# Order of semaphore waits in a fused attention and mixture kernel, with the making of one head's v weights split over three steps

**Profile.** The page is one execution under the profiler, slowest core; times in us unless marked ns, Lnnn a source line. Parts: engine busy times, 40 slices in busy tenths (PEclk is TensorE's granted clock), DMA queues, the critical chain, the costliest instruction groups (busy, mean ns, idle before and its releaser), DMA issues.

```text
span 1638.1 us, 37768 instructions
## 1 busy us (share of the span) xinstructions
PE 1605.0 (98%) x14878; PEld 892.8 (54%) x14878; DVE 1399.9 (85%) x2176; ACT 1252.8 (76%) x2158; POOL 1132.7 (69%) x942
## 2 busy tenths in 40 slices
PE   9989999999999999999999999999999999899999
PEld 8845555555555555555555555555555555566665
DVE  5868888888888888888888888888888888878887
ACT  3458888888888888888888888888888888532222
POOL 1077778877787778777877787778777787633332
PEclk9999999999999999999999999999999999999999
DMA  8401000001000100010001000100000002022221
GB/s 306 138 4 38 11 24 2 27 14 34 1 28 14 34 1 28 14 34 2 27 15 33 2 27 14 34 2 27 14 1 28 25 7 86 27 71 85 78 78 52
DMA packets 32317, 60.83 MB, mean 37 GB/s; under 512 B 11512, under 2 KB 14392, under 8 KB 31888
## 3 DMA queue, kind: packets, MB, share of 16 engines
q1 hardware_dynamic: 32144, 58.42, 10.9%
HBM read 47.46 MB, written 10.95 MB: 36 GB/s over the span
## 4 chain that ended last, share of the span: by engine, by line
PE 66%; DVE 16%; POOL 6%; issue 5%; ACT 1%; DVEq 0%; POOLq 0%
PE banks L840 17%; PE banks L755 16%; PE banks L780 10%; DVE q_sin L1129 9%; PE banks L769 5%; PE banks L896 5%; DVE accT L1192 4%; PE banks L799 4%; PE banks L825 3%; DVE pT L1178 2%; PE banks L939 2%; PE banks L881 2%; POOL q_f L1400 2%; PE banks L867 1%; POOL k_f L1385 1%
## 5 line engine op out<-in xcount | busy, mean ns | idle before, releaser
L755 PE MATMUL banks<-hT,w_q 128*128 128x512 f16 x2048 | 547.1, 380 | 8.5 <-DVE q_sin L1129 4.8
L1523 ACT ACTIVATE banks<-banks,ratios 128x512 f32<-128x512 f32 x768 | 503.4, 664 | 61.8 <-PE banks L755 53.1
L840 PE MATMUL banks<-o_hl,w_o 128*128 128x512 f16 x2048 | 545.2, 380 | 3.2 <-ACT banks L1533 1.5
L1533 ACT ACTIVATE banks<-banks,ratios 128x512 f32<-128x512 f32 x768 | 481.8, 660 | 43.5 <-PE banks L840 40.7
L1400 POOL TENSOR_TENSOR q_f<-q_f,q_sin 128x1024 f32<-128x1024 f32 x128 | 301.5, 2356 | 78.4 <-DVE q_sin L1129 78.4
L840 PEld LDWEIGHTS banks<-o_hl,w_o 128*128 128x128 f16 x2048 | 180.8, 98 | 262.5 <-issue 35.4
L1129 DVE TENSOR_TENSOR q_sin<-banks,rope_q 64x1024 f32<-64x1024 f32 x256 | 312.7, 1222 | 8.2 <-POOL q_f L1400 2.6
L755 PEld LDWEIGHTS banks<-hT,w_q 128*128 128x128 f16 x2048 | 189.1, 98 | 237.1 <-ACT banks L1523 34.2
L780 PE MATMUL banks<-w_v,hT 128*128 128x128 f16 x3072 | 194.2, 220 | 0.0
L1120 DVE TENSOR_SCALAR banks<-banks,ratios 128x512 f32<-128x512 f32 x192 | 145.2, 756 | 54.4 <-PE banks L769 54.4
L780 PEld LDWEIGHTS banks<-w_v,hT 128*128 128x128 f16 x3072 | 178.3, 98 | 22.0 <-issue 0.5
(11 more groups left out here) (131 smaller groups left out, 1955.9 us busy)
## 6 DMA issues: line engine op xcount, KB each, us to landing
codes<-in_codes SPq DMA_DIRECT2D x40, 512.0 KB, 3.6
accT<-in_xT SPq DMA_DIRECT2D x16, 512.0 KB, 9.9
hT<-in_x SPq DMA_DIRECT2D x32, 256.0 KB, 2.8
out<-codes SPq DMA_DIRECT2D x31, 256.0 KB, 2.0
v_s<-in_v_scales SPq DMA_DIRECT2D x8, 256.0 KB, 4.5
hT<-aggb_rows SPq DMA_DIRECT2D x1, 2048.0 KB, 7.1
f_src<-in_base_T SPq DMA_DIRECT2D x4, 256.0 KB, 9.5
base_rows<-f_hl SPq DMA_DIRECT2D x4, 256.0 KB, 3.2
```

What stands on the lines that cost most here:

```text
L755: mm = pe.matmul(banks[:, tile], w.q[:, n[2], kt * RF * HD + tile * HD:kt * RF * HD + (tile + 1) * HD], hT[:, n[1], kt, hp], start=kt == 0 ...
L840: mm = pe.matmul(o_bank(tile), w.o[:, p[2], h * D + tile * P:h * D + (tile + 1) * P], o_hl[:, op, h], start=h == 0 and op == 0, stop=op == ...
L1523: act.activation(banks[:, tile], banks[:, tile], ACT.Copy, scale=w.ratios[:, n[0], tile, kt:kt + 1]).then_inc(q_scaled[tile], 1)
L1533: act.activation(o_bank(tile), o_bank(tile), ACT.Copy, scale=w.ratios[:, p[0], RF + tile, h:h + 1]).then_inc(o_scaled[tile], 1)
```

**Timings so far.**

| what | value |
| --- | --- |
| median of the timed runs | 1638.66 us |
| span of the profiled execution | 1638.1 us |
| PE (TensorE matmul) busy | 1605.0 us, 98% |
| PEld (TensorE weight load) busy | 892.8 us, 54% |
| DVE busy | 1399.9 us, 85% |
| ACT busy | 1252.8 us, 76% |
| POOL busy | 1132.7 us, 69% |
| TensorE clock, 806 to 1000 us | 1.00 of full speed |
| chain that ended last | PE 66%, DVE 16%, POOL 6%, issue 5%, ACT 1% |

**Task.**

```python
def _dequant(codes, scales):
    w = codes.astype(jnp.float32) - 8.0
    return w * jnp.repeat(scales, GS, axis=0)
...
q = _rope((hidden_states @ _dequant(q_codes, q_scales)) as heads)
k = _rope((hidden_states @ _dequant(k_codes, k_scales)) as heads)
v = (hidden_states @ _dequant(v_codes, v_scales)) as heads
k, v = each repeated 4 times
scores = jnp.einsum('bhqd,bhkd->bhqk', q, k) * scale + mask[None, None]
attn = jax.nn.softmax(scores, axis=-1)
out = jnp.einsum('bhqk,bhkd->bhqd', attn, v)
return out @ _dequant(o_codes, o_scales)
...
x = x + attention(convolution(x, cond_128, ...))
x = x + ffn(mixing(x, cond_128, ...))
```

**Change tried.** The order of all work on every engine stays. `make_v` becomes three pieces: the scaled codes (`make_f`) go to chunk 0, the product with the scales and its 16-bit copy (`make_v_high`) stay in chunk 1, and the rest after rounding (`make_v_low`) goes to chunk 2 ahead of the q piece. On TensorE, VectorE and POOL, waits that another wait in the same list already implies are removed, and where several waits stand before one instruction some are put in another order.

```diff
--- before.py
+++ after.py
@@ -127,15 +127,19 @@
         self.wait_piece(pool, g, 0)
         pool.tensor_scalar(self.k[:, g % 2], self.codes[:, 0, 0:KT * HD], -8.0, 1.0, ALU.add, ALU.mult)
 
-    def make_v(self, pool, g):
+    def make_f(self, pool, g):
+        pool.tensor_scalar(self.f[:], self.codes[:, 0, KT * HD:], -8.0, WSCALE, ALU.add, ALU.mult).then_inc(self.piece_done, 1)
+
+    def make_v_high(self, pool, g):
         pool.wait_ge(self.v_s_loaded, 16 * (g + 1))
-        pool.tensor_scalar(self.f[:], self.codes[:, 0, KT * HD:], -8.0, WSCALE, ALU.add, ALU.mult).then_inc(self.step, 1)
-        pool.wait_ge(self.step, 3 * g + 1)
+        pool.wait_ge(self.piece_done, PIECES * g + 1)
         pool.tensor_tensor(self.f[:], self.f[:], self.v_s[:], ALU.mult).then_inc(self.step, 1)
-        pool.wait_ge(self.step, 3 * g + 2)
+        pool.wait_ge(self.step, 2 * g + 1)
         pool.tensor_copy(self.v[:, g % 2, 0], self.f[:]).then_inc(self.step, 1)
-        pool.wait_ge(self.step, 3 * g + 3)
-        pool.tensor_tensor(self.v[:, g % 2, 1], self.f[:], self.v[:, g % 2, 0], ALU.subtract).then_inc(self.piece_done, 1)
+
+    def make_v_low(self, pool, g):
+        pool.wait_ge(self.step, 2 * g + 2)
+        return pool.tensor_tensor(self.v[:, g % 2, 1], self.f[:], self.v[:, g % 2, 0], ALU.subtract)
 
     def make_qo(self, pool, g, j):
 
@@ -503,7 +507,9 @@
     @block.gpsimd
     def _(pool):
         w.make_k(pool, 0)
-        w.make_v(pool, 0)
+        w.make_f(pool, 0)
+        w.make_v_high(pool, 0)
+        w.make_v_low(pool, 0)
         for j in range(1, PIECES):
             w.make_qo(pool, 0, j)
         pool.wait_ge(scale_step, 3)
@@ -744,10 +750,10 @@
             else:
                 if n[1] == 0 and n[0]:
                     pe.wait_ge(w_ready, n[0])
-                if at(n):
-
+                if at(n) and tile in (0, 3):
+
+                    pe.wait_ge(q_sin_done[tile // 2], at(n))
                     pe.wait_ge(q_cos_done[tile // 2], at(n))
-                    pe.wait_ge(q_sin_done[tile // 2], at(n))
                 if tile == 1 and at(n) >= 2:
 
                     pe.wait_ge(out_ready[3], at(n) - 1)
@@ -788,7 +794,6 @@
             for pair in range(2):
                 pe.wait_ge(q_ready[pair], at(i) + 1)
             if at(i):
-                pe.wait_ge(sc_read, at(i))
                 pe.wait_ge(mask_written, at(i))
             if at(i) == 0:
                 pe.matmul(s_bank, w.ident_b[:], w.mask_b[:].rearrange("p n s -> p (n s)"), start=True, stop=False,
@@ -803,17 +808,15 @@
         def values(p, blocks):
 
             if blocks[0] == 0:
+                if at(p):
+
+                    pe.wait_ge(acc_added[3], at(p))
+                    pe.wait_ge(acc_added[2], at(p))
                 pe.wait_ge(p_ready, at(p) + 1)
                 pe.wait_ge(v_ready, at(p) + 1)
-                pe.wait_ge(sc_read, at(p) + 1)
                 if p != LAST:
 
-                    pe.wait_ge(q_cos_done[0], at(p) + 2)
                     pe.wait_ge(q_sin_done[0], at(p) + 2)
-                if at(p):
-
-                    for tile in (2, 3):
-                        pe.wait_ge(acc_added[tile], at(p))
             else:
 
                 for b in range(2):
@@ -831,8 +834,9 @@
             if h:
                 pe.wait_ge(o_scaled[tile], 3 * at(p) + h)
             else:
-                for b in range(TB):
-                    pe.wait_ge(out_ready[b], at(p) + 1)
+                if tile == 0:
+                    for b in (0, 2, 1, 3):
+                        pe.wait_ge(out_ready[b], at(p) + 1)
                 if tile >= 2:
 
                     pe.wait_ge(acc_added[tile - 2], at(p) + 1)
@@ -1122,13 +1126,13 @@
         def turn(n, pair, which, src, dst):
 
             n_parts = src.stop - src.start
-            for tile in (2 * pair, 2 * pair + 1):
-                dve.wait_ge(q_psum[tile], KT * at(n) + KT)
             t = w.rope_q[src, n[2], which, 2 * pair:2 * pair + 2].unsqueeze(2).broadcast_to([n_parts, 2, CHUNK // S, S])
             q = banks[src, 2 * pair:2 * pair + 2].rearrange("p t (b s) -> p t b s", s=S)
             return dve.tensor_tensor(dst.rearrange("p t (b s) -> p t b s", s=S), q, t, ALU.mult)
 
         def turn_cos(n, pair):
+            for tile in (0, 1) if pair == 0 else (3, 2):
+                dve.wait_ge(q_psum[tile], KT * at(n) + KT)
             if n[1] == 0 and n[0]:
                 dve.wait_ge(w_ready, n[0])
             if at(n):
@@ -1136,9 +1140,6 @@
             turn(n, pair, 0, slice(0, P), q_f[:, 2 * pair:2 * pair + 2]).then_inc(q_cos_done[pair], 1)
 
         def turn_sin(n, pair):
-            if n[1] == 0 and n[0]:
-                dve.wait_ge(w_ready, n[0])
-
             if pair or at(n):
                 dve.wait_ge(q_ready[1 - pair], at(n) + pair)
             for h in range(2):
@@ -1378,7 +1379,6 @@
             if at(n):
 
                 pool.wait_ge(k_ready, at(n))
-
             pool.wait_ge(q_ready[0], at(n) + 1)
             for h in range(2):
                 src = slice(64 * (1 - h), 64 * (2 - h))
@@ -1394,7 +1394,6 @@
             pool.tensor_tensor(k_f[:, 0], k_f[:, 0], k_f[:, 1], ALU.add).then_inc(k_ready, 1)
 
         def add_q(n, pair):
-            pool.wait_ge(q_cos_done[pair], at(n) + 1)
             pool.wait_ge(q_sin_done[pair], at(n) + 1)
             q = q_f[:, 2 * pair:2 * pair + 2]
             pool.tensor_tensor(q, q, q_sin[:], ALU.add).then_inc(q_ready[pair], 1)
@@ -1413,16 +1412,14 @@
             pool.wait_ge(probs_T, at(i) + 1)
             if at(i):
 
-                for b in range(TB):
-                    pool.wait_ge(pv_psum[b], at(i))
+                pool.wait_ge(pv_psum[TB - 1], at(i))
             pool.tensor_copy(pT_hl[:, 0], pT[:]).then_inc(p_hi, 1)
 
         def v_high(n):
             pool.wait_ge(v_moved, at(n) + 1)
             if at(n) >= 2:
 
-                for b in range(TB):
-                    pool.wait_ge(pv_psum[b], at(n) - 1)
+                pool.wait_ge(pv_psum[TB - 1], at(n) - 1)
             pool.tensor_copy(v_hl[:, n[1] % 2, 0], v_f[:]).then_inc(v_hi, 1)
 
         def v_low(n):
@@ -1451,9 +1448,12 @@
                     pool.wait_ge(v_psum, CHUNKS * g)
                 if ch == 0:
                     w.make_k(pool, g + 1)
+                    w.make_f(pool, g + 1)
                 else:
-                    w.make_v(pool, g + 1)
+                    w.make_v_high(pool, g + 1)
             elif ch < 6:
+                if ch == 2:
+                    w.make_v_low(pool, g + 1)
                 if ch == 2 and g:
                     for tile in range(RF):
                         pool.wait_ge(q_psum[tile], KT * CHUNKS * g)
```

**Predicted.** The prediction took TensorE, running almost without gaps at 20.73 us a step, as the bound, leaving longer steps and short waits to win: 1638.7 - 3.3 (v weights) - 2 (waits) = 1633.4 us, range 1627.5 to 1638.

**After the run.** Faster: a run takes 0.70% less time than it did.

The changed kernel takes 1627.76 us (median, 1627.13 to 1628.30) against 1638.61 us for the kernel before on the same chip: a ratio of 0.9930, 95% interval 0.9916 to 0.9944, so 10.9 us less by the medians. Its profiled execution has a span of 1626.5 us.

The account below looks back on a forecast made before the run.

Parts of the forecast that it names:

- POOL's v weights delay the softmax's shift: Steps where POOL makes v weights: shift 1.1 us late, step 0.47 us longer; seven such steps give 3.3 us.
- the step receiving the moved operation has idle time enough: POOL step receiving the 1.16 us operation: 1.72 us idle before its shift, so nothing new should arise.
- the dropped and reordered waits mostly stand where the engine is busy anyway: Dropped and reordered waits in the loop: mostly no gain expected, except one wait on the path.
- the one on the path is TensorE's before the values: Values start 0.15 us after VectorE's addition, 64 times, at most 9.6 us; about 0.03 us back each, 2 us.
- waits behind the one that ends last would be paid after its release: Counter-case: about 0.12 us in each of 64 steps (7.7 us), ending at 1643 us; slower by over 0.2%: chance 0.09.

**Why the prediction came out too small.**

The direction held, and so did the range, near its lower end of 1627.5 us (forecast 1633.4 us, measured 1627.8 us), but the gain was 10.9 us where 5.3 us was forecast.

The main cause of the measured outcome is the order of VectorE's waits before the cosine product of q (the first product of its rotary step), with the spreading of the v weights second. With that order alone changed, the kernel took 1634.0 us against 1639.4 us before, ratio 0.9966 (0.9954 to 0.9978), or 5.6 us. With that order alone put back into the changed kernel it took 1633.0 us, and the ratio to before was 0.9965 instead of 0.9930. With the wait for the last q projection written behind another, a wait instruction stood between that projection's end and the product's start, 0.08 us in all; with it foremost 0.03 us was left.

- That POOL's v weights delay the softmax's shift and lengthen those steps by 0.47 us each, worth 3.3 us: right. Spread over three steps and nothing else changed, the kernel took 1635.8 us against 1639.9 us, ratio 0.9978 (0.9968 to 0.9987), or 3.6 us. Six steps were long and not seven (2.8 us). The trace of that run also has a normal last step instead of one 1.24 us too long; other runs without the split have a normal one too, so that part isn't shown to be the split's.
- That the step receiving the moved operation has idle time enough: right. POOL still sat idle for 0.69 us before the shift.
- That "the dropped and reordered waits mostly stand where the engine is busy anyway" and that the one on the path is TensorE's before the values, the product of the softmax with v, worth 2 us: this is the step that failed. That wait shrank from 0.15 to 0.06 us, three times the 0.03 us assumed, yet moving it alone in the kernel before gave a ratio of 0.9995 (0.9985 to 1.0005) and took 0.01 us off a plain step. TensorE then waited for VectorE's low halves of the output, which had only 0.02 us to spare. What paid were two waits that the sum had at nothing. From the last q projection to the cosine product 0.06 us went (0.69 to 0.63 us), 63 times, together with 0.11 us at each turn to the next head, though the chain of waits of the kernel before showed the 0.04 us of VectorE's sequencer there. And 0.03 us a step went between VectorE's addition of output tile 1 and the output projection of tile 3.
- That waits behind the one that ends last would be paid after its release, with 1643 us as the result: it didn't happen. With the last-ending wait foremost the values started 0.06 us after the release, with it at the end 0.15 us.

The two parts measured alone make 5.6 + 3.6 = 9.2 us; both of their traces lack the long last step, so by steps they are worth less. The rest wasn't measured alone, but the traces place most of it. The 0.03 us before the output projection of tile 3 is gone in all four traces in which TensorE's implied waits were dropped and there in the four others; over 63 steps it would be 1.9 us, an estimate from these starts. The values' earlier start adds little: 0.01 us in a plain step, and the 0.07 us of one step at each turn, which is gone in the four traces with the new order before the values and there in the four with the old, together about 1 us. Putting back only that order in the changed kernel gave 1629.7 us, ratio 0.9943 (0.9926 to 0.9960), which can't be told from the changed kernel's 0.9930.

**What to carry to other kernels.**

In a loop of several engines, find every chain that leads from a step back to itself before pricing a wait, and how much each has to spare where two meet: here the second had 0.02 us, and 0.09 us won on the first alone took 0.01 us off the step. Where several waits stand before one instruction, look whether a separate wait instruction runs after the last event; here a change of order alone took that 0.06 us out of every step before VectorE's cosine product. And compare the lengths of all steps: the few long ones show what a side job costs, however busy the engines look.

**What the runs showed of the hardware that was not expected.**

- The order of waits alone moved the start of an instruction: by 0.06 us on VectorE (0.69 to 0.63 us behind the projection's start) and by 0.09 us on TensorE (0.15 to 0.06 us behind the addition's end), with the number of waits unchanged in the two runs that moved one order each in the kernel before.
- The page's chain puts 88% of the changed kernel's span on TensorE and 5% on VectorE, though TensorE waits for VectorE's low halves of the output in each step: the first output projection starts 0.06 us after they end. In the chain of the changed kernel (start, duration, what) that wait hides in the length of a TensorE piece:

```profile
796.08 0.86 PE banks L761 x4
796.95 0.95 PE banks L844 x4
797.89 0.43 PE banks L761 x2
```

  Four matmuls take 0.86 us in the first line; the 0.95 us of the second hold a wait of about 0.09 us at its start.
- Single steps of 21.04 to 21.15 us, from the third step on and apart from those with v weights, stand in the four traces with the old order of VectorE's waits before the cosine product (one or two in each) and in none of the four with the new order. What makes them long wasn't found. Each trace is one execution, and the last step's extra 1.24 us, in the kernel before and in the changed kernel without the split, stays open too.
